# 1/length of q as the exponential's scale, small rotary tables and a last stage in halves, in a kernel of three attention blocks on 8 cores

## The chip, the cores and the metric

The kernel runs on the 8 cores of one Trainium2 chip. Each core works alone on two of the sixteen sequences; nothing passes between cores. The metric is the device time of the slowest core in microseconds. The kernel before took 320.56 us (median of 3 runs, 320.23 to 320.74).

A core has five engines with a queue each: TensorE (PE: matrix products and transposes into PSUM), VectorE (DVE), ScalarE (ACT: activation functions and copies), GpSimd (POOL) and SyncE (SP, which here only starts DMAs). An engine works off its queue strictly in order, and waits at an instruction until the semaphores named there have been raised by the others.

## The reference

The input is 16 sequences of 512 tokens with 128 features. A residual block with causal attention (16 heads of 8, 4 groups of keys) comes first, then a local-attention transformer of two layers (8 heads of 64, windows of 64 tokens), and a last normalisation. What matters here, cut from the reference:

```python
# causal attention: rotary turn of q and k, pairs of columns
re = xe * cos - xo * sin;  ro = xe * sin + xo * cos
# local layers, for each of two
h = shift_token(x); q, k, v = split(h @ wqkv)
q = l2norm(q) * qs                      # q / |q| per token and head
k = l2norm(k) * ksc
q, k = rotary_xpos(q, k)                # cos, sin, and a scale by position
sim = einsum(q * 8, k)                  # each window sees itself and the one before
attn = softmax(where(mask, -max, sim))
x = x + attn_out @ wo
h = layernorm(shift_token(x)); a, g = split(h @ w1 + b1)
x = x + (a * gelu(g)) @ w2 + b2
```

The whole is wrapped in a normalised residual: x + norm(block(norm(x))), which gives the last stage its mean, variance and final addition. Because q/|q| differs from q by one number per token and head, and the scores are linear in q, softmax(scores/|q|) can be had from scores of the unscaled q.

## The kernel before

A sequence's 512 tokens lie as four tiles of 128 tokens. Every stage is a small function ("task") called with a layer, a sequence (0 or 1) and an argument, which may be a tile, a pair of heads or a head. One table, ORDER, lists all 1099 tasks of the program with the PSUM bank that each fills; every engine walks the same list and emits its own tasks in that sequence. So ORDER sets the queue of each engine, and also who does a copy: a task with the ending `_v` is done by VectorE, the same task without it by ScalarE or GpSimd. Two double banks (pa, pb) and four single banks (s0 to s3) go round; a task that fills a bank waits until the bank's last reader is done.

The course of a sequence is: load x; statistics and projection; rotary turn (`causal_rope_cos` on GpSimd, `causal_rope_sin` on VectorE); packing and transposes; scores, row maxima, transposed scores, exponentials, masking on GpSimd (`causal_select`), values; division, output projection, two normalisations. Then for each layer: `project_qk` (six products per tile); `square` on ScalarE and `square_sums` on VectorE for the lengths; `rope` (three products from PSUM, L995 to L997) and `rope_add` (L529); `limit` (L1001); `seed` (a start value for 1/length by logarithm and exponential); `newton` (three small operations that end in `rs`, L346 to L348); `scale` (L540), which multiplies each half, q (even numbers) and k (odd), by `rs`; transposes `turn_q` and `turn_k` and their copies; `scores` (L1329); `row_max` (L1009); `exp` (L788, one activation per tile with its sum); `invert` and `weigh` (L545); transposed weights, `values`, `out`. A normalisation and the gated feed-forward part follow (`gate`, `gelu`, `hidden`, `product`, `down`). The second layer's `down` leaves the tokens on the partitions, and the last stage is `last_variance`, `last_seed`, `last_rstd`, `last_finish` (L1127, L1133), `last_store`.

The two sequences are interleaved: while one is in its attention, which is TensorE's work, the other is in its projection and rotary stage, which is VectorE's.

## Time and profile before

| what | value |
|---|---|
| median of 3 runs | 320.56 us (320.23 to 320.74) |
| the profiled execution | 321.25 us; span of its slowest core 319.5 us |
| spans of the 8 cores | 311.9 to 319.5 us, mean granted TensorE clock 0.957 to 0.977 |
| TensorE busy | 277.3 us (87%) |
| VectorE busy | 268.9 us (84%) |
| ScalarE busy | 188.5 us (59%) |
| GpSimd busy | 138.3 us (43%) |
| read from memory, written | 5.88 MB, 0.52 MB |

The profile is one execution on its slowest core. Busy time is the time in which an engine has an instruction under way; TensorE's is pipelined, so that a busy TensorE isn't one at its peak. The granted clock is TensorE's, as a share of full speed. In a row of the timeline stand the start, the duration, the engine, the line of the kernel, the operation, what is written and read, a count, and in brackets the idle time before it with what ended it; neighbours of one line are merged, and a merged row's time is from the first start to the last end.

### The profile page before, as it was taken

What the parts mean: (1) busy time and instruction counts of PE and PEld (TensorE: products, weight loads), DVE (VectorE), ACT (ScalarE), POOL (GpSimd) and SP (SyncE); (2) the same over time, 40 slices, a digit from 0 to 9 for tenths busy, and PEclk for the clock granted to TensorE, in tenths of its full rate; (3) what the DMA queues carried; (4) which work ended last, traced back from release to release, by engine and by line L of the source; (5) the groups of instructions that cost most, each with busy time, mean ns of one, the idle gap of its engine ahead of it and who ended that gap; (6) DMA issues with size and microseconds to landing.
All of it is one profiled execution on the core that took longest, in us unless ns stands there. A gap on an engine that the chain in (4) does not pass through costs nothing.

```text
span 319.5 us, 6680 instructions; the slowest of 8 cores (311.9 to 319.5 us)
## 1 busy us (share of the span) xinstructions
PE 277.3 (87%) x2438; PEld 189.5 (59%) x2438; DVE 268.9 (84%) x559; ACT 188.5 (59%) x519; POOL 138.3 (43%) x262
## 2 busy tenths in 40 slices
PE   2549999999999995898998999998787789999980
PEld 1537766676655662865756766455565567675750
DVE  4698999779688999989999886789999999475746
ACT  2131776537567983359768895362576579865430
POOL 6130063354347496902977341006798862130000
PEclk9966999999999999599999999999799999999995
DMA  4595000000000000003122000000040500000002
GB/s 95 168 250 225 2 1 3 2 0 0 2 3 0 1 2 0 0 3 64 54 50 67 2 3 2 0 2 1 0 115 2 117 1 4 2 3 1 0 2 66
DMA packets 4832, 10.51 MB, mean 33 GB/s; under 512 B 448, under 2 KB 3264, under 8 KB 4544
## 3 DMA queue, kind: packets, MB, share of 16 engines
q1 hardware_dynamic: 4800, 10.08, 11.9%
q8 instruction: 20, 0.33, 0.4%
q14 instruction: 12, 0.10, 0.1%
HBM read 5.88 MB, written 0.52 MB: 20 GB/s over the span
## 4 chain that ended last, share of the span: by engine, by line
PE 55%; DVE 25%; issue 5%; ACT 4%; POOL 3%; DVEq 0%; ACTq 0%
PE psum L1201 8%; PE psum L1223 6%; PE psum L1378 6%; PE psum L1236 5%; PE psum L1153 5%; PE psum L1351 4%; DVE local_own L995 4%; PE psum L1360 4%; PE psum L1339 4%; DVE ss L977 3%; PE psum L1204 2%; ACT local_own L788 2%; DVE local_own L540 2%; DVE crossed_qk L996 2%; PE psum L1329 2%
## 5 line engine op out<-in xcount | busy, mean ns | idle before, releaser
L721 ACT ACTIVATE causal_own<-psum 128x512 f32<-128x512 f32 x80 | 43.7, 602 | 21.5 <-PE psum L1223 21.0
L913 DVE TENSOR_REDUCE causal_own<-psum 128x2 f32<-128x768 f32 (+3 forms) x44 | 48.1, 1123 | 6.4 <-PE psum L1204 6.0
L788 ACT ACTIVATE local_own<-psum,neg_max 128x128 f32<-128x128 f32 x128 | 45.4, 386 | 8.9 <-DVE neg_max L1009 8.8
L529 POOL TENSOR_TENSOR local_own<-local_own,crossed_qk 128x512 f32<-128x512 f32 x28 | 36.4, 1316 | 27.3 <-DVE crossed_qk L997 27.3
L545 POOL TENSOR_TENSOR local_own<-local_own,rden 128x512 f32<-128x512 f32 x20 | 23.5, 1187 | 42.8 <-DVE rden L1062 42.8
L611 POOL TENSOR_TENSOR idle<-idle 128x1 f32<-128x1 f32 x80 | 16.8, 211 | 54.2 <-ACT causal_own L721 54.1
L540 POOL TENSOR_TENSOR local_own<-local_own,rs 128x512 f32<-128x512 f32 x25 | 29.2, 1189 | 7.6 <-DVE rs L348 6.6
L1201 PE MATMUL psum<-causal_kT,causal_qT 128*128 128x256 f32 (+3 forms) x128 | 31.7, 356 | 0.0
L1153 PE MATMUL psum<-ident,causal_own 128*128 128x128 f32 x120 | 21.0, 311 | 11.7 <-DVE causal_own L906 5.8
L1223 PE MATMUL psum<-causal_qmT,causal_kT 128*128 128x384 f32 (+3 forms) x128 | 31.1, 348 | 0.0
L633 POOL TENSOR_SCALAR_AFFINE_SELECT causal_own<-causal_own 128x256 f32<-128x256 f32 (+1 forms) x80 | 28.9, 362 | 0.0
L788 ACT ACTIVATION_READ_ACCUMULATOR local_own<-psum,neg_max 128x1 f32 x128 | 28.8, 225 | 0.0
L1281 PE MATMUL psum<-w_high,h_high 128*128 128x512 f32 x48 | 22.3, 465 | 5.9 <-DVE crossed_qk L997 2.3
L1223 PEld LDWEIGHTS psum<-causal_qmT,causal_kT 128*128 128x128 f32 x128 | 19.9, 189 | 10.3 <-issue 6.6
L763 ACT ACTIVATE sq<-psum 128x1024 f32<-128x1024 f32 x16 | 16.4, 1026 | 14.3 <-PE psum L1283 13.9
L1153 PEld LDWEIGHTS psum<-ident,causal_own 128*128 128x128 f32 x120 | 15.6, 160 | 15.5 <-DVE causal_own L906 6.3
L1009 DVE TENSOR_REDUCE neg_max<-psum 128x8 f32<-128x1024 f32 x16 | 19.5, 1217 | 5.1 <-PE psum L1329 5.0
L1304 PE MATMUL psum<-ident,local_own 128*128 128x128 f32 x128 | 19.4, 296 | 4.7 <-POOL local_own L540 2.6
L1236 PE MATMUL psum<-causal_own 128*32 128x384 f32 (+3 forms) x256 | 23.2, 443 | 0.0
L1378 PE MATMUL psum<-local_own,w_centred 128*128 128x512 f32 (+1 forms) x48 | 23.1, 597 | 0.1
L695 ACT COPY local_own<-psum 128x512 f32<-128x512 f32 x28 | 16.1, 601 | 10.7 <-PE psum L1339 6.3
L1201 PEld LDWEIGHTS psum<-causal_kT,causal_qT 128*128 128x128 f32 x128 | 18.8, 197 | 5.0 <-issue 3.5
(154 smaller groups left out, 612.2 us busy)
## 6 DMA issues: line engine op xcount, KB each, us to landing
local_own<-local_own SPq DMA_DIRECT2D x4, 512.0 KB, 4.4
ffn<-local_ffn SPq DMA_DIRECT2D x2, 793.5 KB, 14.0
w_raw<-local_w SPq DMA_DIRECT2D x2, 768.0 KB, 12.6
local_own<-local_own SPq DMA_DIRECT2D x4, 384.0 KB, 5.6
tabs<-tab SPq DMA_DIRECT2D x2, 512.0 KB, 13.1
x<-x SPq DMA_DIRECT2D x2, 256.0 KB, 5.4
out<-local_own SPq DMA_DIRECT2D x4, 128.0 KB, 1.9
cos<-cos SPq DMA_DIRECT2D x1, 320.0 KB, 7.8
```

The source lines that it names most:

```text
L529: eng.tensor_tensor(qk[b][:, i, which], qk[b][:, i, which], crossed_of(i, l, b)[:, which], ALU.add).then_inc(roped[on_vector("rope_add", n ...
L540: eng.tensor_tensor(a, a, factor, ALU.mult).then_inc(scaled[on_vector("scale", n, l, b)], 1)
L545: eng.tensor_tensor(probs[b][:, h % 4], probs[b][:, h % 4], rden[b][:, h, :].rearrange("p (i a) -> p i a", a=1).to_broadcast([P, TT, P]), ...
L633: pool.affine_select(out=a, in_=a, compare_op=ALU.is_ge, fill=0.0, base=0, pattern=[[0, len(columns)], [1, P]], channel_multiplier=-1).the ...
L721: act.activation(probs_c[b][:, f % SLOTS], bank, ACT.Exp, scale=SCALE1).then_inc(read, 1)
L788: last = act.activation(probs[b][:, h % 4, i, :], bank[:, a, i * P:(i + 1) * P], ACT.Exp, bias=neg_max[b][:, h, i:i + 1], accum_out=sums[b ...
L913: dve.tensor_reduce(qpack[b][:, i, js[0]:js[-1] + 1, two, NEG_MAX].rearrange("p j g -> p g j"), bank[:, :, 0:len(js) * w].rearrange("p g ( ...
L1153: last = pe.transpose(bank[:, t * P:(t + 1) * P], src(t), ident[:])
L1201: pe.matmul(bank[:, a, n * w:(n + 1) * w], qT_c[b][:, j, i * P:(i + 1) * P], kT_c[b][:, 2 * a + gp, 0:w], start=(n == 0), stop=False, skip ...
L1223: last = pe.matmul(bank[:, col:col + T - s * P], kT_c[b][:, g, s * P:(s + 1) * P], qmT[b][:, j % 2, s * P:T], start=True, stop=True)
L1236: last = pe.matmul(bank_of[which][ROWS * g:ROWS * (g + 1), s * P:T], v_c[b][:, s, g, :], probs_c[b][:, slot, col:col + T - s * P], start=( ...
L1378: pe.matmul(bank[0:r, :], w1c[:, l, half, c * P:c * P + r], h2[b], start=True, stop=True).then_inc(full, 1)
```

## The change

- **1/length of q.** The multiplications of the q halves are gone: 16 of the 32 `scale` tasks. `turn_q` waits for `rope_add` instead of `scale`. The row maxima are first taken raw, then multiplied by `rs` in a new small operation on VectorE, which waits for the first by a semaphore and for `newton`. Each exponential of the local layers gets a tile of one number per row as its scale, beside the bias that it had.
- **Rotary tables.** The tables of the causal block hold one head (8 columns) instead of twenty; they are read repeated along the heads. cos and sin are 16 KB each instead of 320.
- **The last stage.** Its PSUM tiles lie in the two banks of a double bank instead of one single bank; the last chunk of `down` is a task of its own for each half (`last_down`), and statistics, start value and root are made per half. The finish of each half waits by a step counter.
- **Order.** ORDER is written anew throughout, 1091 tasks. Some tasks change their engine:

| task | on VectorE | on the other engine |
|---|---|---|
| scale (k alone after) | 7, now 2 | 25, now 14 (GpSimd) |
| rope_add | 4, now 3 | 28, now 29 (GpSimd) |
| weigh | 12, now 10 | 20, now 22 (GpSimd) |
| causal_copy_o | 4, now 0 | 4, now 8 (ScalarE) |
| copy_v | 5, now 1 | 11, now 15 (ScalarE) |
| copy_q | 5, now 2 | 11, now 14 (ScalarE) |
| copy_k | 2, now 5 | 14, now 11 (ScalarE) |
| copy_o | 6, now 8 | 10, now 8 (ScalarE) |
| copy_p | 14, now 13 | 18, now 19 (ScalarE) |

The core of the diff:

```diff
-    lay = lambda a: np.tile(a, (1, QK1 // DH1)).reshape(TT, P, QK1).transpose(1, 0, 2).astype(np.float32)
+    lay = lambda a: a.reshape(TT, P, DH1).transpose(1, 0, 2).astype(np.float32)
...
-                cols = PARTS[part]
-                pool.tensor_tensor(turned[b][:, :, cols], qkv[b][:, :, cols], cos[:, :, cols], ALU.mult).then_inc(rope_step[b][part], 1)
+                heads_of = lambda a: a[b][:, :, PARTS[part]].rearrange("p i (n d) -> p i n d", d=DH1)
+                of = heads_of(qkv)
+                pool.tensor_tensor(heads_of(turned), of, cos[:].rearrange("p i (a d) -> p i a d", a=1).to_broadcast([P, TT, of.shape[2], DH1]),
+                                   ALU.mult).then_inc(rope_step[b][part], 1)
...
                     last = act.activation(probs[b][:, h % 4, i, :], bank[:, a, i * P:(i + 1) * P], ACT.Exp,
-                                          bias=neg_max[b][:, h, i:i + 1], accum_out=sums[b][:, h, i:i + 1])
+                                          bias=neg_max[b][:, h, i:i + 1],
+                                          scale=rs[b][:, i * 2 * HEADS + h:i * 2 * HEADS + h + 1], accum_out=sums[b][:, h, i:i + 1])
...
-                dve.tensor_reduce(neg_max[b][:, 2 * p:2 * p + 2, :], bank.rearrange("p a (i k) -> p a i k", i=TT),
-                                  AX, ALU.max, negate=True).then_inc(maxed, 1)
+                two = slice(2 * p, 2 * p + 2)
+                dve.tensor_reduce(raw_max[b][:, two, :], bank.rearrange("p a (i k) -> p a i k", i=TT), AX, ALU.max, negate=True).then_inc(row_maxed, 1)
+                dve.wait_ge(row_maxed, plan.count("row_max", p, l, b))
+                dve.wait_ge(dve_step, plan.steps_done("newton", 0, l, b))
+                dve.tensor_tensor(neg_max[b][:, two, :], raw_max[b][:, two, :],
+                                  rs[b].rearrange("p (i x h) -> p x h i", x=2, h=HEADS)[:, 0, two, :], ALU.mult).then_inc(maxed, 1)
...
-                until(pe, scaled, "scale", 2 * i, l, b)
+                until(pe, roped, "rope_add", 2 * i, l, b)
...
+            def last_variance(l, b, half):
+                step = steps(dve, "last_variance", half, l, b)
+                if half:
+                    to_read(dve, "down", 0, DEPTH - 1, b)
+                else:
+                    dve.wait_ge(first_down[b], 1)
+                which, _ = flow.at("down", 0, DEPTH - 1, b)
+                two = slice(2 * half, 2 * half + 2)
+                statistics(step, stats[b][:, two], mv[b][:, two], var4[b][:, two], lambda t: last_tile(which, 2 * half + t))
...
+            def last_down(l, b, half):
...
+                for t in range(2 * half, 2 * half + 2):
+                    last = pe.matmul(last_tile(which, t), hid[b][r, c, t * P:(t + 1) * P], w2(l, c)[r], start=False, stop=True,
+                                     skip_group_check=True)
+                last.then_inc(filled[which] if half else first_down[b], 1)
...
 ORDER = """
-newton:0:0:0 ... scale_v:2:0:0 rope_add_v:6:0:0 ... scale_v:0:0:0 scale_v:4:0:0 rope_add:5:0:0 scale:1:0:0 scale:3:0:0
+newton:0:0:0 ... rope_add:4:0:0 scale:5:0:0 turn_q:0:0:0:s1 turn_q:1:0:0:s2 ... scale:3:0:0 scale:1:0:0 ... rope:3:0:0
```

What moves on VectorE's queue, at three places. The first is layer 0 of sequence 0, from the small operations that end in `rs` (1/length) to the output bias of the other sequence's causal block (`causal_bo_sb`); `local_own<-local_own,rs` is the multiplication by 1/length, `rden_c` the causal division. Before:

```order
L348 SCALAR_TENSOR_TENSOR rs<-tmp,seeds 128x64
L921 RECIPROCAL rden_c<-psum 128x16
L922 TENSOR_TENSOR causal_own<-psum,rden_c 128x16x8
L921 RECIPROCAL rden_c<-psum 128x16
L922 TENSOR_TENSOR causal_own<-psum,rden_c 128x16x8
L540 TENSOR_TENSOR local_own<-local_own,rs 128x512
L529 TENSOR_TENSOR local_own<-local_own,crossed_qk 128x512
L540 TENSOR_TENSOR local_own<-local_own,rs 128x512 x2
L928 TENSOR_TENSOR causal_own<-psum,causal_bo_sb 128x512
```

and now:

```order
L532 TENSOR_TENSOR local_own<-local_own,crossed_qk 128x512
L345 TENSOR_TENSOR tmp<-seeds 128x64
L346 SCALAR_TENSOR_TENSOR tmp<-tmp,ss 128x64
L347 SCALAR_TENSOR_TENSOR rs<-tmp,seeds 128x64
L931 RECIPROCAL rden_c<-psum 128x16
L932 TENSOR_TENSOR causal_own<-psum,rden_c 128x16x8
L931 RECIPROCAL rden_c<-psum 128x16
L932 TENSOR_TENSOR causal_own<-psum,rden_c 128x16x8
L1005 TENSOR_TENSOR local_own<-psum,tabs 128x1024
L1006 TENSOR_TENSOR crossed_qk<-psum,tabs 128x16x32
L1007 TENSOR_TENSOR crossed_qk<-psum,tabs 128x16x32
L938 TENSOR_TENSOR causal_own<-psum,causal_bo_sb 128x512
```

The three multiplications are gone, one addition stands ahead of 1/length, and the last tile's rotary step, which stood ahead of it, now stands behind.

The second place is layer 1, behind 1/length of sequence 1; `neg_max` are the row maxima of sequence 0, `rden` marks the weighing of the probabilities. Before:

```order
L348 SCALAR_TENSOR_TENSOR rs<-tmp,seeds 128x64
L1009 TENSOR_REDUCE neg_max<-psum 128x8
L540 TENSOR_TENSOR local_own<-local_own,rs 128x512 x2
L1028 COPY local_own<-psum 128x4x128
L1009 TENSOR_REDUCE neg_max<-psum 128x8
L1024 COPY local_own<-psum 128x4x128
L1062 RECIPROCAL rden<-sums 128x8
L1024 COPY local_own<-psum 128x4x128
L545 TENSOR_TENSOR local_own<-local_own,rden 128x512 x2
```

and now:

```order
L347 SCALAR_TENSOR_TENSOR rs<-tmp,seeds 128x64
L1020 TENSOR_REDUCE raw_max<-psum 128x8
L1023 TENSOR_TENSOR neg_max<-raw_max,rs 128x8
L543 TENSOR_TENSOR local_own<-local_own,rs 128x512
L1020 TENSOR_REDUCE raw_max<-psum 128x8
L1023 TENSOR_TENSOR neg_max<-raw_max,rs 128x8
L1042 COPY local_own<-psum 128x4x128 x2
L1076 RECIPROCAL rden<-sums 128x8
L1042 COPY local_own<-psum 128x4x128
```

One multiplication by 1/length is left of two, each row maximum is followed by its small multiplication, and the two weighings have gone to GpSimd.

The third place is the end of VectorE's queue, from the last statistics of sequence 1. Before:

```order
L838 BN_STATS stats<-psum 128x6 x4
L840 MEMSET pause 128x1
L842 BN_AGGR mv<-stats 128x2 x4
L844 TENSOR_SCALAR var_1<-mv 128x4
L1127 TENSOR_SCALAR local_own<-psum,mv,rstd_0 128x128 x2
L1133 TENSOR_TENSOR local_own<-local_own,x 128x256
L1127 TENSOR_SCALAR local_own<-psum,mv,rstd_0 128x128 x2
L1133 TENSOR_TENSOR local_own<-local_own,x 128x256
L346 TENSOR_TENSOR tmp_1<-seed_1 128x4
```

and now:

```order
L846 BN_STATS stats<-psum 128x6 x2
L848 MEMSET pause 128x1
L850 BN_AGGR mv<-stats 128x2 x2
L852 TENSOR_SCALAR var_1<-mv 128x2
L345 TENSOR_TENSOR tmp_1<-seed_1 128x2
L346 SCALAR_TENSOR_TENSOR tmp_1<-tmp_1,var_1 128x2
L347 SCALAR_TENSOR_TENSOR rstd_1<-tmp_1,seed_1 128x2
L345 TENSOR_TENSOR tmp_1<-seed_1 128x2
L346 SCALAR_TENSOR_TENSOR tmp_1<-tmp_1,var_1 128x2
L347 SCALAR_TENSOR_TENSOR rstd_1<-tmp_1,seed_1 128x2
L1148 TENSOR_SCALAR local_own<-psum,mv,rstd_0 128x128 x2
L1151 TENSOR_TENSOR local_own<-local_own,x 128x256
```

The statistics shown are those of the second half. The finishing blocks of sequence 0, which stood between statistics and root of sequence 1, now stand behind both roots.

## Rows read from the trace of the kernel before

**Rows 1.** The page: busy time, and the chain by line

```profile
PE 277.3 (87%) x2438; PEld 189.5 (59%) x2438; DVE 268.9 (84%) x559; ACT 188.5 (59%) x519; POOL 138.3 (43%) x262
...
PE psum L1201 8%; PE psum L1223 6%; PE psum L1378 6%; PE psum L1236 5%; PE psum L1153 5%; PE psum L1351 4%; DVE local_own L995 4%; PE psum L1360 4%; PE psum L1339 4%; DVE ss L977 3%; PE psum L1204 2%; ACT local_own L788 2%; DVE local_own L540 2%; DVE crossed_qk L996 2%; PE psum L1329 2%
```

**Rows 2.** Busy time by stage: PE, PEld, DVE, ACT, POOL; granted clock, DMA share, GB/s

```profile
0.00:25.00 25.00, 10.58 (x46) 9.20 (x47) 16.89 (x66) 5.81 (x12) 9.52 (x28) 0.88 0.67 177
25.00:110.00 85.00, 84.88 (x631) 56.30 (x630) 73.69 (x142) 52.42 (x99) 32.47 (x131) 0.97 0.05 19
```

**Rows 3.** Busy time by stage, the local layers

```profile
122.00:141.00 19.00, 14.67 (x125) 10.86 (x121) 17.80 (x48) 6.83 (x17) 10.90 (x9) 0.82 0.00 1
141.00:176.00 35.00, 31.50 (x317) 22.99 (x321) 33.44 (x55) 27.15 (x95) 21.64 (x18) 1.00 0.23 54
...
249.00:262.00 13.00, 9.63 (x146) 7.09 (x139) 13.00 (x17) 9.02 (x47) 11.76 (x10) 1.00 0.22 54
262.00:300.00 38.00, 37.98 (x500) 26.53 (x496) 26.14 (x62) 28.75 (x108) 6.66 (x6) 1.00 0.01 2
```

**Rows 4.** Timeline of VectorE, 9 to 17 us

```profile
9.31 0.29 DVE L838 BATCH_NORM_STATS2 stats<-x 128x6 f32<-128x128 f32 x1 [2.79 <-issue]
...
12.32 0.74 DVE L872 SCALAR_TENSOR_TENSOR causal_own<-psum,rstd,causal_bias_sb 128x192 f32<-128x192 f32 x2 [0.94 <-DMA causal_bias_sb<-causal_b]
...
14.66 2.37 DVE L882 TENSOR_TENSOR causal_own<-causal_own,sin 128x64 f32<-128x64 f32 x4 [0.35 <-DMA sin<-sin]
```

**Rows 5.** DMA issues: what, KB each, median us from issue to landing

```profile
sin<-sin SPq DMA_DIRECT2D x1, 320.0 KB, 11.2
...
causal_bias_sb<-causal_b SPq DMA_DIRECT2D x1, 96.0 KB, 9.9
```

**Rows 6.** Timeline, 122 to 134 us and 225.9 us

```profile
122.10 2.73 DVE L1001 TENSOR_SCALAR ss<-ss 128x64 f32<-128x64 f32 x1
122.28 2.51 POOL L529 TENSOR_TENSOR local_own<-local_own,crossed_qk 128x512 f32<-128x512 f32 x2
...
128.84 0.71 DVE L540 TENSOR_TENSOR local_own<-local_own,rs 128x512 f32<-128x512 f32 x1
...
130.92 2.97 DVE L540 TENSOR_TENSOR local_own<-local_own,rs 128x512 f32<-128x512 f32 x2
...
225.93 0.24 DVE L1001 TENSOR_SCALAR ss<-ss 128x64 f32<-128x64 f32 x1
```

**Rows 7.** Groups by line and shape: busy us, mean ns of one, idle before

```profile
L540 POOL TENSOR_TENSOR local_own<-local_own,rs 128x512 f32<-128x512 f32 x25 | 29.2, 1189 | 7.6 <-DVE rs L348 6.6 <-DVE local_own L529 0.6
...
L529 DVE TENSOR_TENSOR local_own<-local_own,crossed_qk 128x512 f32<-128x512 f32 x4 | 4.9, 1240 | 0.0
...
L1032 DVE COPY local_own<-psum 128x512 f32<-128x512 f32 x5 | 3.3, 683 | 0.0
L1062 DVE RECIPROCAL rden<-sums 128x8 f32<-128x8 f32 x16 | 3.1, 196 | 1.8 <-ACT local_own L788 1.6
```

**Rows 8.** Timeline of VectorE, 249 to 262 us

```profile
255.42 2.56 DVE L545 TENSOR_TENSOR local_own<-local_own,rden 128x512 f32<-128x512 f32 x2
```

**Rows 9.** Timeline of ScalarE, 19 to 27 us

```profile
19.03 2.42 ACT L709 ACTIVATE causal_kT<-psum,in_group 128x512 fp32r<-128x512 f32 x4 [7.28 <-PE psum L1153]
...
25.45 1.07 ACT L695 CAST causal_qT<-psum 128x512 fp32r<-128x512 f32 x2 [1.54 <-PE psum L1153]
```

**Rows 10.** Timeline of the tail, 304 to 318 us

```profile
304.10 0.69 ACT L808 ACTIVATE local_own<-psum,bias 128x512 f32<-128x512 f32 x1 [1.03 <-PE psum L1378]
...
305.65 1.28 ACT L678 ACT_TABLE_LOAD   x1
...
308.52 0.75 DVE L1096 SCALAR_TENSOR_TENSOR local_own<-psum,bias,local_own 85x512 f32<-85x512 f32 x1 [1.89 <-PE psum L1378]
...
310.62 0.89 DVE L838 BATCH_NORM_STATS2 stats<-psum 128x6 f32<-128x128 f32 x4
...
316.82 0.42 DVE L1133 TENSOR_TENSOR local_own<-local_own,x 128x256 f32<-128x256 f32 x1
```

393 lines of the change are left out of this document (200 added, 193 removed).

## The prediction

> **What bounds the kernel now.** I read the page's first two sections, then the busy time by stage, then the chain of waits, then the timeline at the places where the chain leaves TensorE. The page gives TensorE 277.3 us of 319.5 and VectorE 268.9 [rows 1]; the stages show that they take turns. From 25 to 110 us and from 262 to 300 us TensorE is never idle while VectorE has slack [rows 2, 3]: there only a shorter TensorE queue helps, and this change takes nothing off it. From 122 to 176 us and from 228 to 262 us (projection, rotary, scaling and first softmax of each layer) VectorE is the full one, 13.00 of 13.00 us from 249 to 262 [rows 3], and the chain runs over it. The start is bound by loads: both engines idle before 9.3 us until the second sequence's x lands [rows 4]. The tail is a chain of short operations. So VectorE time is worth something in a quarter of the span, and saved loads only in the first 15 us.
>
> **The start (tables of 16 KB instead of 320 KB each, and order).** The bias took 9.9 us and sin 11.2 us to land [rows 5], with x and cos under way beside them. With 2 x 304 KB less, x and bias land earlier. Bound above: VectorE's three idle times, 2.79 + 0.94 + 0.35 = 4.1 us [rows 4]. Bound below: 0, if x lands as before. I take 2.5 less 0.5, since the new order puts a second start value on ScalarE ahead of the one waited for and three small operations on VectorE ahead of the first bias: **-2.0**. What follows is a full TensorE, which moves up as a block. The broadcast of the table (repeated along the heads) keeps the element counts of the products, so I cost it at nothing; if the four-level pattern were slower, the two rotary stretches, 2.4 us each [rows 4], would show it.
>
> **Layer 0, first sequence.** A multiplication by 1/length of one 128x512 half costs VectorE 0.71 us alone and 1.5 beside GpSimd's [rows 6]. Three go here: 0.71 + 2.97 = 3.7 us. One rotary addition comes to VectorE, +1.24 [rows 7], and the last rotary step moves behind the three small operations that make 1/length, where GpSimd's queue (four factors for k instead of five in all) has four other pieces to do. A further item: the limiting of the squares took 2.73 us beside a GpSimd addition, 0.24 us elsewhere [rows 6]. In the new order a GpSimd addition may again stand beside it, so I take 1.0 of the 2.5. Sum: -3.7 + 1.24 - 1.0 = **-3.4**; bounds -4.9 (all of the 2.5) and 0 (GpSimd's additions, 1.3 each, are late in its place).
>
> Here a rule is weighed. The limiting waits while GpSimd's addition runs, and a scaling beside GpSimd's takes 1.5 us instead of 0.71 [rows 6]. The Trainium skill (SBUF — State Buffer, "SBUF: two separate sides") says that VectorE with two SBUF inputs and a GpSimd operation that reads SBUF take a shared port pair in turn, for a whole instruction. The trace agrees with it in these rows. The rule also speaks against the change, because the new multiplication of the row maxima has two SBUF inputs; what it would do here is the rival below.
>
> **Layer 0, second sequence (140.8 to 176.5 us, between two first row maxima).** On VectorE the stretch loses one scaling (1.5), two rotary additions (2.5), four copies of v (2.7), one of q and one of p (1.4), gains two copies of k (1.35; a copy is 0.68, an addition 1.24 [rows 7]), two weighings (2.56 for two beside GpSimd [rows 8]) and three new multiplications. That of 128x8 numbers isn't in the trace; the nearest is the reciprocal of the same shape, 0.196 us [rows 7], and I take 0.2 with its wait. Sum -8.1 + 3.9 + 0.6 = -3.6. TensorE has only 3.5 us of idle time in 35 [rows 3] and ScalarE takes the v copies, so I pass on **-3.0** (bounds -3.6 and 0).
>
> **Layer 1.** Until the second 1/length VectorE's list is the same; nothing is won there, though TensorE gets its q tiles before their factor is known. From 249 to 262 us it loses a scaling (1.5), two weighings (2.56 [rows 8]) and, net, one copy (0.7), and gains four small multiplications (0.8): -3.9. TensorE was busy 9.63 of those 13 us, and then full [rows 3], so of this I take **-2.5** (bounds -3.9 and 0).
>
> **The exponential's scale as a tile.** The kernel before has it in one place: four copies with a factor per partition took 2.42 us with 0.69 for one, so (2.42 - 0.69) / 3 = 0.58 from start to start, against 1.07 - 0.59 = 0.48 for plain copies of the same size [rows 9]. That is 0.10 us for each of 128 exponentials, 12.8 us on ScalarE. It is 59% busy [rows 1], so most is hidden behind TensorE; on the chain the exponentials hold 2% of the span [rows 1], 6.4 us, at 0.34 a piece with the read of its sum (386 and 225 ns, overlapping) some 19 pieces: **+2.0**. Bounds 0 and +12.8. The new multiplication delays each first exponential by 0.2; in the stretches where TensorE is full other heads cover it.
>
> **The tail.** The last two matmul groups now free the first half of the tiles about 0.5 us sooner. Before, VectorE needed 6.6 us from the last statistics (310.62) to the last addition's end (317.24) [rows 10]: 1.51 of statistics, two finishing blocks of 1.1 under the wait for the start value, 0.55 for the root, two more blocks. Now the statistics come in halves (1.05 each by the same rows, 2.1), the root twice (1.1), and all four blocks follow (4.5): 7.7 and a short wait, 7.9. Less 0.5: **+0.8**. Two more loads of a function table (1.28 us each [rows 10]) go ahead of the last gelu; in the kernel before 3.7 us lie between the end of the second to last gelu and the last product, and 1.28 + 0.4 + 1.28 + 0.69 (two loads, a start value at two operations of 0.2, a gelu) is 3.65, so they just fit. If they don't, up to 2.6 more; bounds -0.5 and +3.4.
>
> **Sum:** -2.0 - 3.4 - 3.0 - 2.5 + 2.0 + 0.8 = -8.1 us. The profiled execution took 321.25 us (a span of 319.5 and 1.75 around it), so that one would take 313.15; it lay 0.7 us above the median of the runs, 320.56, and from the median I forecast **312.5 us**. Its own range is 309.5 to 316.
>
> **Rivals.**
> (a) VectorE's time comes through in full: all bounds on the good side in the four stretches (4.1 + 4.9 + 3.6 + 3.9 = 16.5) with +2.8 for exponentials and tail, 306.9. For it: VectorE is 98% busy there [rows 3], and less idling lifts the granted clock, 0.82 from 122 to 141 us. Against: in the last three of these stretches VectorE would give back 12.4 us, and TensorE idles there for only 4.3 + 3.5 + 3.4 = 11.2 [rows 3].
> (b) Only the start and the first sequence gain; TensorE eats the rest: -2.0 - 3.4 + 2.8, 318. For it: 262 to 300 us TensorE is full.
> (c) Slower: the order of the causal stage. All 85 us are full on TensorE at clock 0.97 [rows 2], the whole list there is new, and the four copies of the values' output go from VectorE to ScalarE, behind the exponentials in its queue. The place is TensorE's queue from 25 to 110 us. If it came to idle there as it does from 122 to 141 us (4.3 of 19, 23% [rows 3]) on half of the stretch, 42 x 0.23 = 9.8 us would be lost: 322.3. It decides from 8.1 us of new idle time. Against: ScalarE has 33 us free there.
> (d) Slower: the small multiplication waits for GpSimd. If each of the 16 found GpSimd in a 1.19 us operation [rows 7], they would take 16 x 1.19 = 19 us, of which about nine fall in full VectorE stretches: +10.7, so 323. It decides from 0.9 us a piece. Against: GpSimd is busy 6.66 us of 38 from 262 to 300. The page named above is the one whose rule gives this time.
> (e) The scale per row costs ScalarE nothing or isn't hidden at all: inside the bounds of its term, no case of its own.
>
> **How the numbers follow.** Forecast 0.55, (a) 0.16, (b) 0.14, (c) 0.10, (d) 0.05. The range 305.5 to 319.5 holds the forecast, (b) and most of (a). Within 0.2% (0.6 us, what a measurement here can just tell from no change) lies only the end of (b): 0.05. Faster by more 0.81, slower by more 0.14, which is (c), (d) and little else.
>
> **What would show it.** Start: x of the second sequence before 8 us and the rotary product before 13 us. Layer 0: no factor product on VectorE between 1/length and the output's bias, and the first row maximum of sequence 0 some 5 us sooner; of sequence 1 some 8 us sooner. Exponentials 0.44 us from start to start, ScalarE at 65% or more. Small multiplications near 0.2 us; a mean above 0.6 would mean (d). TensorE idle by over 5 us from 25 to 110 would mean (c). Tail: from the last statistics to the last addition 7.5 to 8 us. The forecast is wrong if the causal stage moves by more than the start does.

## The result and the profile after

The changed kernel took 323.63 us (median of 4 runs, 323.09 to 325.64) beside 320.65 us for the kernel before: a ratio of 1.0113, 95% interval 1.0084 to 1.0143. It is 1.1% slower, where 312.5 us and a gain were forecast. In a second comparison, on another chip, it was 1.0137 [1.0103, 1.017].

VectorE was relieved as planned, and ScalarE took on work: it is 64% busy, where 65% or more was forecast. The page of the kernel after, to be held against [rows 1] (busy time, then the chain that ended last, then the groups of the exponential and of the row maximum; their columns are busy us and mean ns of one):

```profile
span 321.4 us, 6703 instructions; the slowest of 8 cores (318.8 to 321.4 us)
PE 280.8 (87%) x2438; PEld 188.2 (59%) x2438; DVE 259.6 (81%) x572; ACT 205.9 (64%) x532; POOL 128.3 (40%) x254
DVE 35%; PE 34%; ACT 14%; issue 8%; POOL 2%; DVEq 0%; ACTq 0%; POOLq 0%
...
L793 ACT ACTIVATE local_own<-psum,neg_max,rs 128x128 f32<-128x128 f32 x128 | 57.4, 497 | 6.4 <-DVE neg_max L1023 4.5
L793 ACT ACTIVATION_READ_ACCUMULATOR local_own<-psum,neg_max,rs 128x1 f32 x128 | 31.1, 243 | 0.0
L1020 DVE TENSOR_REDUCE raw_max<-psum 128x8 f32<-128x1024 f32 x16 | 19.6, 1222 | 6.7 <-PE psum L1348 6.6
```

VectorE is 9.3 us less busy than in [rows 1], ScalarE 17.4 us more, and the exponentials now hold the first place in the chain by line (8%; in [rows 1] it was 2%). The busy time by stage shows which engine filled up. Columns: stretch, its length, then busy us and instructions of PE, PEld, DVE, ACT, POOL, and the granted clock, DMA share and rate:

```profile
25.00:110.00 85.00, 83.56 (x622) 54.06 (x622) 71.20 (x134) 53.15 (x100) 32.64 (x134) 0.99 0.01 2
122.00:141.00 19.00, 16.07 (x165) 12.17 (x166) 17.30 (x61) 11.13 (x34) 8.15 (x8) 1.00 0.01 1
141.00:176.00 35.00, 31.04 (x341) 21.80 (x340) 28.96 (x47) 30.40 (x98) 20.26 (x16) 1.00 0.23 54
173.00:190.00 17.00, 15.93 (x269) 11.41 (x268) 12.98 (x33) 16.89 (x71) 6.32 (x6) 1.00 0.01 2
249.00:262.00 13.00, 10.64 (x128) 8.27 (x130) 10.78 (x17) 10.39 (x46) 7.59 (x7) 0.74 0.43 103
262.00:300.00 38.00, 37.06 (x482) 24.99 (x478) 26.81 (x67) 28.99 (x103) 9.75 (x8) 1.00 0.01 2
```

From 249 to 262 us VectorE came down from full [rows 3] to 10.78 of 13, but from 173 to 190 us ScalarE is busy 16.89 us of 17. TensorE, full before, idles 0.94 us of the 38 after 262.

**A ruler for the comparisons.** Which task ends when is no measure between two orders: an order can bring one result forward and push others back. Three points behind which both orders have done nearly the same work give a better one: the first product with the sin table, the first and the third time that 1/length is made (layer 0 and layer 1, sequence 0), and the last addition. In the kernel after (start, length, engine, line):

```profile
12.85 1.83 DVE L892 TENSOR_TENSOR causal_own<-causal_own,sin 128x256 f32<-128x256 f32 x2
...
124.75 0.23 DVE L347 SCALAR_TENSOR_TENSOR rs<-tmp,seeds 128x64 f32<-128x64 f32 x1
...
226.82 0.23 DVE L347 SCALAR_TENSOR_TENSOR rs<-tmp,seeds 128x64 f32<-128x64 f32 x1
...
318.63 0.43 DVE L1151 TENSOR_TENSOR local_own<-local_own,x 128x256 f32<-128x256 f32 x1
```

The differences are 111.90 us (causal stage), 102.07 (layer 0) and 91.81 (layer 1 and tail). In the kernel before they are 112.93, 100.13 and 89.10. So, on the slowest core of each run, the causal stage is 1.0 us shorter, layer 0 1.9 longer, layer 1 with the tail 2.7 longer, together +3.6 us; the measured ratio says +3.6 too. (For the kernels below the two agree within 1.0 us, except e4 with 1.4 and n1 with 2.3.) The moment at which the ruler begins is not in it: over the 20 profiles of this study it scattered from 12.81 to 14.66 us with the big tables and from 11.97 to 15.16 with the small ones.

All kernels of this study by this ruler, each read on the slowest core of its profiled execution, with their measured ratios:

| kernel | 1st us | causal | layer 0 | layer 1, tail | ratio to before [95%] |
|---|---|---|---|---|---|
| before | 14.66 | 112.93 | 100.13 | 89.10 | 1 |
| after | 12.85 | 111.90 | 102.07 | 91.81 | 1.0113 [1.0084, 1.0143] |
| e1 tables alone | 12.76 | 113.20 | 100.16 | 89.17 | 0.9981 [0.9952, 1.0009] |
| e2 halves alone | 13.42 | 112.85 | 100.12 | 90.22 | 1.0022 [1.0000, 1.0045] |
| e3 q's factor as scale alone | 12.85 | 112.50 | 102.87 | 90.69 | 1.0098 [1.0065, 1.0131] |
| e4 all parts, order before | 12.43 | 112.32 | 102.77 | 91.89 | 1.0106 [1.0072, 1.0140] |
| g3 neither tile nor small product | 13.58 | 112.70 | 97.45 | 85.68 | 0.9796 [0.9772, 0.9820] |
| g2 small product only | 13.20 | 112.59 | 99.13 | 87.26 | 0.9898 [0.9878, 0.9918] |
| g1 tile only | 12.81 | 112.50 | 101.37 | 89.80 | 1.0046 [1.0026, 1.0066] |
| g4 before, plus tile | 13.93 | 113.30 | 103.72 | 91.71 | 1.0190 [1.0157, 1.0222] |
| h1 after, no tile | 13.30 | 112.17 | 99.35 | 91.03 | 1.0029 [1.0003, 1.0054] |
| h2 after, neither | 15.16 | 112.31 | 98.69 | 89.96 | 0.9953 [0.9930, 0.9975] |
| m1 tile in layer 1, seq. 0 | 14.01 | 112.15 | 100.13 | 89.86 | 1.0011 [0.9986, 1.0036] |
| m2 tile in seq. 0 | 12.50 | 112.20 | 101.25 | 91.12 | 1.0064 [1.0040, 1.0088] |
| x4 after again | 11.97 | 111.92 | 102.08 | 91.74 | 1.0137 [1.0103, 1.0170] |
| x1 new order, then old | 13.54 | 111.98 | 102.44 | 91.89 | 1.0137 [1.0111, 1.0163] |
| x2 old order, then new | 13.63 | 111.46 | 104.77 | 91.81 | 1.0195 [1.0170, 1.0220] |
| x3 feed-forward as before | 12.57 | 112.06 | 102.58 | 91.81 | 1.0144 [1.0117, 1.0172] |
| n1 scale, copies moved | 12.09 | 112.83 | 103.51 | 93.28 | 1.0161 [1.0136, 1.0186] |
| n2 q multiplied, copies moved | 14.90 | 112.95 | 102.16 | 90.18 | 1.0099 [1.0069, 1.0129] |

On the slowest cores, kernels that share order and instructions in a stretch agree to 0.15 us in the last two columns (e1 with before, x4 with after; in the last column also e4 with x1, and x2 and x3 with after). In the causal column they don't: e1, e4, m1, m2, x2, n1 and n2 have the same instructions and order up to the first root, and lie between 111.46 and 113.20 us. A difference under 1.7 us can't be read there.

**The slowest core and the seven others.** The slowest core sets the measured time, but it isn't like all the others, and the same traces hold all eight. In the kernel before, layer 0 takes 100.11 to 100.16 us on the eight cores and the last column 89.00 to 89.19; the causal stage goes from 109.04 to 113.16. In the kernel after, the causal stage takes 111.70 to 112.02, layer 0 102.03 to 102.15, and the last column falls into two groups: 91.67 to 91.81 us on cores 1, 2, 3 and 6, whose granted TensorE clock from 246 to 262 us is 0.79, and 89.44 to 89.56 on the other four, where it is 0.89 or 1.00. x4, the same kernel on another chip, has one core at 0.79 with 91.74 and seven at 0.89 or 1.00 with 89.45 to 89.57. So 2.2 of the 2.7 us that the slowest core loses in layer 1 and the tail are lost only where the clock is low, and the 1.9 of layer 0 everywhere. Whether the low clock makes the stretch long, or both have one cause, no run here tests.

### The profile page after: what moved, and what is told of

The parts are those of the page before. It is cut to its first block, busy times and chain, and to the rows that moved or that the text cites. A ratio compares the mean times of both kernels' runs of the same rounds, so it can differ in the third digit from the quotient of the medians.

```text
span 321.4 us, 6703 instructions; the slowest of 8 cores (318.8 to 321.4 us)
## 1 busy us (share of the span) xinstructions
PE 280.8 (87%) x2438; PEld 188.2 (59%) x2438; DVE 259.6 (81%) x572; ACT 205.9 (64%) x532; POOL 128.3 (40%) x254
## 4 chain that ended last, share of the span: by engine, by line
DVE 35%; PE 34%; ACT 14%; issue 8%; POOL 2%; DVEq 0%; ACTq 0%; POOLq 0%
ACT local_own L793 8%; DVE local_own L1005 5%; PE psum L1220 5%; PE psum L1242 4%; DVE ss L987 4%; PE psum L1255 4%; DVE causal_own L923 3%; PE psum L1397 3%; PE psum L1370 3%; PE psum L1358 2%; PE psum L1172 2%; DVE raw_max L1020 2%; DVE crossed_qk L1007 2%; DVE crossed_qk L1006 2%; ACT sq L768 2%
## 5 line engine op out<-in xcount | busy, mean ns | idle before, releaser
L793 ACT ACTIVATE local_own<-psum,neg_max,rs 128x128 f32<-128x128 f32 x128 | 57.4, 497 | 6.4 <-DVE neg_max L1023 4.5
L548 POOL TENSOR_TENSOR local_own<-local_own,rden 128x512 f32<-128x512 f32 x22 | 26.2, 1201 | 50.7 <-DVE rden L1076 50.7
L1220 PE MATMUL psum<-causal_kT,causal_qT 128*128 128x384 f32 (+3 forms) x128 | 31.2, 353 | 1.8 <-ACT causal_kT L714 1.0
L1242 PE MATMUL psum<-causal_qmT,causal_kT 128*128 128x512 f32 (+3 forms) x128 | 32.1, 350 | 0.3 <-ACT causal_own L726 0.2
L793 ACT ACTIVATION_READ_ACCUMULATOR local_own<-psum,neg_max,rs 128x1 f32 x128 | 31.1, 243 | 0.0
L638 POOL TENSOR_SCALAR_AFFINE_SELECT causal_own<-causal_own 128x256 f32<-128x256 f32 (+1 forms) x80 | 29.9, 374 | 0.0
L1020 DVE TENSOR_REDUCE raw_max<-psum 128x8 f32<-128x1024 f32 x16 | 19.6, 1222 | 6.7 <-PE psum L1348 6.6
L1255 PE MATMUL psum<-causal_own 128*32 128x512 f32 (+3 forms) x256 | 23.4, 444 | 0.6 <-POOL causal_own L638 0.6
L987 DVE TENSOR_REDUCE ss<-sq 128x16 f32<-128x1024 f32 x16 | 19.4, 1212 | 1.7 <-ACT sq L768 1.5
L1323 PEld LDWEIGHTS psum<-ident,local_own 128*128 128x128 f32 x128 | 15.6, 149 | 8.7 <-DVE local_own L543 3.0
```

The lines of the kernel that those rows point to most:

```text
L638: pool.affine_select(out=a, in_=a, compare_op=ALU.is_ge, fill=0.0, base=0, pattern=[[0, len(columns)], [1, P]], channel_multiplier=-1).the ...
L793: last = act.activation(probs[b][:, h % 4, i, :], bank[:, a, i * P:(i + 1) * P], ACT.Exp, bias=neg_max[b][:, h, i:i + 1], scale=rs[b][:, i ...
L987: dve.tensor_reduce(ss[b][:, i * 16:(i + 1) * 16], sq[:].rearrange("p x (h d) -> p (x h) d", d=DH), AX, ALU.add).then_inc(ss_made, 1)
L1220: pe.matmul(bank[:, a, n * w:(n + 1) * w], qT_c[b][:, j, i * P:(i + 1) * P], kT_c[b][:, 2 * a + gp, 0:w], start=(n == 0), stop=False, skip ...
L1242: last = pe.matmul(bank[:, col:col + T - s * P], kT_c[b][:, g, s * P:(s + 1) * P], qmT[b][:, j % 2, s * P:T], start=True, stop=True)
L1255: last = pe.matmul(bank_of[which][ROWS * g:ROWS * (g + 1), s * P:T], v_c[b][:, s, g, :], probs_c[b][:, slot, col:col + T - s * P], start=( ...
```

## The experiments

### One part at a time: e1, e2, e3, e4

Theory 1: the scale tile (a number per row, read by each exponential) makes it longer, and ScalarE, not VectorE, then sets the pace. Theory 2: the new order loses. Theory 3: the halves do. The edits take the parts of the change one by one, with the order before (e3 and e4 drop the 16 multiplications of q from it, e2 and e4 put the statistics of the second half behind those of the first).

```diff
 e1: only
+    lay = lambda a: a.reshape(TT, P, DH1).transpose(1, 0, 2).astype(np.float32)
 e2: only last_down, last_variance/last_seed/last_rstd per half
 e3: only
+                                          scale=rs[b][:, i * 2 * HEADS + h:i * 2 * HEADS + h + 1], ...
+                dve.tensor_tensor(neg_max[b][:, two, :], raw_max[b][:, two, :], ...
+                until(pe, roped, "rope_add", 2 * i, l, b)
 e4: e1 + e2 + e3
```

Expected of e1: 

> The kernel before with one part of the change: the small rotary tables, the order and the rest as before. Theory 1 (the per-row scale made each exponential about 0.11 us longer, and ScalarE's chain took up what VectorE saved) and theory 2 (the new order lost it, in the causal stage and in layer 0's feed-forward) both expect a gain here, as neither the scale nor the new order is in it: the first rotary product came 1.8 us sooner in the changed kernel, so 317.5 to 320 us. Slower than 320.7 would say that the table reads by rows themselves (VectorE's and GpSimd's products are of other shapes) cost more than the shorter transfer gives, and would be against both.

Expected of e2: 

> The kernel before with the last stage of the last layer in halves of columns, everything else in the order before and no further table load of ScalarE. Theory 3 (the halves themselves lose: more instructions in a tail in which they stand in a row) expects 321.5 to 322.5 us, as the tail of the changed kernel was 1.5 us longer from the last residual to the end. Theories 1 and 2 expect 320.2 to 321.0: the tail's loss is in the order and its table loads.

Expected of e3: 

> The kernel before with the factor 1/length of q as the exponential's scale per row alone, q's multiplication left out, order and rest as before. Theory 1: each of 128 exponentials takes 0.49 us instead of 0.39; where ScalarE's chain sets the pace the saved VectorE time brings nothing: 321 to 325 us. Theory 2: the exponentials' longer time is mostly hidden and VectorE's saving of some 1.2 us for each multiplication stays: 313 to 318 us.

Expected of e4: 

> All three parts of the change, but the order of the kernel before (less the tasks that are gone); against the changed kernel at 1.0113 of before it differs by the new order alone. Theory 1: 1.005 to 1.02, as the changed kernel. Theory 2: 0.975 to 0.99, as 4.7 us lost in the causal stage, 2.3 in layer 0's feed-forward and 1.5 in the tail come back. In the causal stage the two can be read apart: under theory 2 its stretch from the first scores to the last output bias is as long as before (64.6 us), under theory 1 it may be longer through other causes.

Measured: e1 0.9981, e2 1.0022, e3 1.0098, e4 1.0106. The factor's part alone carries the whole loss; tables and halves are each at the edge of what can be measured, and cancel. The four numbers fit theory 1 (e2 too: 320.9 us, in the range of theories 1 and 2 and below that of theory 3). With the old order the three parts are as slow as with the new one (e4), so the order isn't needed for the loss; whether the new one loses something of its own is asked below. e1 came out at 319.8 us, inside what was expected, but with an interval that includes no gain at all.

### The factor's part taken to pieces: g1 to g4

A second rival came up: the small multiplication between the row maximum and the exponential (theory 5), or that the saved multiplications bring nothing in this order (theory 6). g1, g2 and g3 leave out the factor 1/length of q; where a tile or a product stays, it is of ones.

```diff
 g3: e3 without either
 g1: g3 and
+                                          scale=flat[:, i * 2 * HEADS + h:i * 2 * HEADS + h + 1], ...
 g2: g3 and
+                dve.tensor_tensor(neg_max[b][:, two, :], raw_max[b][:, two, :],
+                                  flat.rearrange("p (i x h) -> p x h i", x=2, h=HEADS)[:, 0, two, :], ALU.mult)
 g4: the kernel before, q multiplied, and the scale line of g1
```

Expected of g3: 

> The kernel before with q's multiplication by 1/length left out and nothing in its place: no scale tile in the exponential, no small multiplication after the row maximum. It leaves out the factor 1/length of q altogether. It shows what VectorE's and GpSimd's saved multiplications are worth by themselves in the order before. Theory 1 (the tile's longer exponentials took the gain) expects 315.5 to 318.5 us, ratio 0.985 to 0.994. Theory 5 (the small multiplication between maximum and exponential took it) expects the same. Theory 6 (in this order the saved multiplications bring nothing, whatever stands in their place) expects 0.998 to 1.002.

Expected of g1: 

> As the kernel with q's multiplication left out and nothing in its place, but each exponential reads a scale per row from a tile of ones; no small multiplication. It leaves out the factor 1/length of q. The run with q's factor as the scale alone measured 1.0098. Theory 1: nearly as much, 1.004 to 1.009, with exponentials of 0.45 to 0.50 us instead of 0.39. Theory 5: 0.985 to 0.994, the tile costs nothing on the path.

Expected of g2: 

> As the kernel with q's multiplication left out and nothing in its place, but with the small multiplication of the row maxima (by ones) on VectorE; the exponential's scale is a constant. It leaves out the factor 1/length of q. Theory 1: at most 16 times 0.25 us more than with neither, 0.988 to 0.998. Theory 5: 1.004 to 1.009.

Expected of g4: 

> The kernel before, q multiplied as before, with one thing added: each of the 128 local exponentials reads its scale per row from a tile of ones instead of taking the constant. The output is as before. Theory 1: slower by what the tile costs on the path, 1.010 to 1.025 (three to seven us: the changed kernel lost between 2.7 and 3.5 us in each layer's attention). Theory 5 and theory 6: 1.000 to 1.004.

Measured, in us of 320 (ratio times 320): neither -6.5; the small product +3.3 on top; the tile +8.0 on top of neither, +6.4 on top of the small product (e3 less g2), +6.1 on top of the kernel before. g3 gained more than any theory had put on it (0.985 to 0.994), so theory 6 falls; g1 and g4 lie where theory 1 had them, so the tile costs what it said. Theory 5 is right for a third: the small product costs 3.3 us, or 0.2 for each of the sixteen on average. I had expected up to 16 times 0.25.

Why the tile isn't hidden is read from the kernel before and from g4, which differ in the tile alone. One stretch of layer 1's softmax, in the kernel before (first the busy times as above, then the chain of waits by line and the share of each):

```profile
262.00:284.00 22.00, 22.00 (x344) 15.79 (x339) 15.34 (x25) 20.17 (x95) 5.93 (x6) 1.00 0.01 3
by line: PE psum L1339 26.3%; PE psum L1360 23.1%; PE psum L1351 22.2%; PE psum L1329 18.8%; PE psum L1326 8.3%; PE psum L1153 1.6%
```

Nearly the same work in g4 (the third root comes 3.2 us later, and the stretch shown is 3 us longer), the chain, two exponentials with their start times, and for comparison two of the kernel before (L788):

```profile
265.00:290.00 25.00, 22.62 (x348) 15.79 (x349) 15.86 (x27) 24.43 (x99) 6.10 (x7) 1.00 0.01 2
by line: ACT local_own L791 67.8%; ACT local_own L696 11.3%; PE psum L1344 6.2%; POOL local_own L546 6.2%; issue 4.7%; PE psum L1356 3.0%; DVE rden L1067 0.9%
...
252.85 0.46 ACT L791 ACTIVATE local_own<-psum,neg_max,flat 128x128 f32<-128x128 f32 x1 [2.59 <-DVE neg_max L1014]
253.21 0.19 ACT L791 ACTIVATION_READ_ACCUMULATOR local_own<-psum,neg_max,flat 128x1 f32 x1
253.30 0.45 ACT L791 ACTIVATE local_own<-psum,neg_max,flat 128x128 f32<-128x128 f32 x1
...
249.62 0.37 ACT L788 ACTIVATE local_own<-psum,neg_max 128x128 f32<-128x128 f32 x1 [2.59 <-DVE neg_max L1009]
249.97 0.36 ACT L788 ACTIVATE local_own<-psum,neg_max 128x128 f32<-128x128 f32 x1
```

Before, TensorE is the full engine and the chain is all its own, but ScalarE is right behind it: 20.17 of 22 us. With the tile an exponential takes 0.44 to 0.45 us from start to start instead of 0.34 to 0.35. With 41 exponentials starting in those 22 us, ScalarE gets 41 x 0.095 = 3.9 us more and had 1.8 free: it becomes the full engine, 24.43 of 25, two thirds of the chain are exponentials, and by this estimate 2.1 us more are due in this stretch alone. The last column of the table has 2.6 between before and g4, and so have most of their other cores. That a full ScalarE is what passes the tile's time on is argued from these figures; a direct test (n1) follows and doesn't bear it out. The Trainium skill (ScalarE: Activation LUTs, "What ACT_TABLE_LOAD costs") puts about 93 ns on each per-partition operand of an activation. This case's traces agree with it: 0.095 us.

The small product, in g2 (VectorE with the GpSimd instruction that lies beside it, and the exponential that waits):

```profile
245.64 1.22 DVE L1019 TENSOR_REDUCE raw_max<-psum 128x8 f32<-128x1024 f32 x1
245.75 2.04 POOL L548 TENSOR_TENSOR local_own<-local_own,rs 128x512 f32<-128x512 f32 x2 [1.92 <-DVE rs L355]
246.90 0.92 DVE L1022 TENSOR_TENSOR neg_max<-raw_max,flat 128x8 f32<-128x8 f32 x1
247.75 0.68 DVE L548 TENSOR_TENSOR local_own<-local_own,rs 128x512 f32<-128x512 f32 x1
247.86 0.37 ACT L796 ACTIVATE local_own<-psum,neg_max 128x128 f32<-128x128 f32 x1 [2.96 <-DVE neg_max L1022]
```

Twelve of the sixteen take 0.17 us and four 0.51 or 0.92, 4.9 us together, so not all of their time reaches the end. This one begins beside a GpSimd multiplication of k and ends as that does (246.90 + 0.92 = 247.82, 245.75 + 2.04 = 247.79). Here the exponential starts 1.00 us after the end of the row maximum; in g3, without the product, 0.04.

### The new order without tile and product: h1, h2

Expected of h1: 

> The changed kernel in its own order, but the exponential's scale is a constant again; the small multiplication of the row maxima stays (by ones). It leaves out the factor 1/length of q. Theory 1 (now with measured prices: the tile 2.5 to 3.0% in the order before) expects that the tile costs the new order about as much, so 0.983 to 0.990. Theory 2 (the new order itself also lost time) expects 0.990 to 1.000: the order before with the same two things measured 0.9898, and the tables and halves add between -0.2 and +0.2%; above that the new order loses.

Expected of h2: 

> The changed kernel in its own order with neither the scale tile nor the small multiplication. It leaves out the factor 1/length of q. In the order before this measured 0.9796. The forecast's sum without its terms for the scale would be 0.97. Theory 1: 0.970 to 0.980. Theory 2: 0.980 to 0.990.

h1 is the changed kernel with a constant scale and the product by ones, h2 has neither; both leave out the factor of q. Measured 1.0029 and 0.9953: on theory 2's side, and beyond what it expected in both. So the tile costs the new order 1.0113 - 1.0029 = 0.8% (2.7 us; against the second measurement of the changed kernel, 3.5), about half of its price in the order before. By the columns it is 2.7 us in layer 0, on every core, and 0.7 to 1.0 in layer 1 between cores of like clock. But without the tile the new order is 1.3 to 1.6% slower than the old one (g2, g3; tables and halves cancel). On the slowest cores most of that stands in the last column, 89.96 against 85.68 and 1.1 for the halves. There, in h2 from 226 to 262 us, TensorE's longest waits are these (engine and line, who is waited for, us, times, longest):

```profile
PE psum L1318 <- DVE local_own L543: 2.8, 1, 2.8
PE psum L1295 <- DVE h_low L982: 2.3, 1, 2.3
```

The transposes wait once for a scaling on VectorE, the projection once for the low part of h; in g3 no single wait of TensorE in that stretch is above 1.8 us. But these waits don't account for the loss: h2's core 2, whose clock is 1.00 from 246 to 262 us, has both of them (2.3 and 2.3 us), and its last column is 87.09 us, 0.3 above g3's 85.67 and 1.1. In h1 the three cores with clock 0.79 there have 91.00 to 91.05 us, the five with 0.89 or 1.00 have 88.33 to 88.81, against 88.4 for g2 and the halves. So in layer 1 the new order loses on some cores only, and what the slowest core waits for there stays open.

### Where the new order wins and loses: x1 to x4

```diff
 x1: new order to the end of layer 0's attention, then the order before
 x2: the order before to there, then the new one
 x3: the new order, but 23 tasks of layer 0's feed-forward as before
-... product:1:0:0 down:1:0:0 down:2:0:0 split_low:0:1:0 normalise:0:0:1
+split_low:0:1:0 gelu:2:0:0 gate:0:0:0:s2 ... normalise:0:0:1 down:2:0:0
```

Expected of x4: 

> The changed kernel once more, unchanged, as the yardstick on this chip for the three spliced orders. Both theories: 1.0113 within 0.3%.

Expected of x1: 

> All three parts of the change; the changed kernel's order up to the end of layer 0's attention, and from there the order before. In the traces the new order lost 2.3 us in layer 0's feed-forward and 1.4 us more than the old one in layer 1's attention, and 0.9 in the tail. Theory 2 (the new order gives back in its later part what it wins in layer 0's attention): 1.0113 less 3.3 to 4.5 us, so 0.997 to 1.002. Theory 7 (the differences in the traces are scatter of single executions, both orders are worth the same everywhere): 1.009 to 1.013.

Expected of x2: 

> The mirror image: all three parts, the order before up to the end of layer 0's attention and the new one from there. Theory 2: the order before measured 1.0106, and the new later part adds 3 to 4.5 us: 1.019 to 1.025. Theory 7: 1.009 to 1.013.

Expected of x3: 

> The changed kernel with 23 tasks of layer 0's feed-forward back in the order before (the stretch from its first matmul to the normalisation): the splitting of the next layer's weights on VectorE, 1.75 us, stands ahead of the feed-forward instead of between the root and the normalisation. Theory 2: 1.7 to 2.5 us less than the changed kernel, 1.0035 to 1.006. Theory 7: 1.009 to 1.013.

Measured: x4 1.0137, x1 1.0137, x2 1.0195, x3 1.0144. Theory 2 in this form is wrong; x1 and x3 lie just above what theory 7 (both orders are worth the same everywhere) expected, 1.009 to 1.013, and x2 well above it. I had read from milestones that layer 0's feed-forward lost 2.3 us in the new order, where the splitting of the weights (1.75 us on VectorE) stands between the root and the normalisation; with the old placing back, x3 gains nothing. That the residual of layer 0's sequence 1 had come 3 us sooner only because it was put ahead of other work of a full TensorE is my reading. Against e4 by the ruler's slowest cores, the new order is 0.7 us better in layer 0 and equal from there on (91.81 against 91.89), as long as the tile is in; the ratios, 1.0113 and 1.0137 against 1.0106, show no gain. On the cores whose clock stays at 0.89 or 1.00 the new order is 2.3 us better in the last column (89.44 to 89.57; e4 has 91.84 to 91.92 on seven cores and 90.71 on one), but the slowest core isn't among them. x2 came out where theory 2 had put it, but not where theory 2 had it lose: its last column is that of all the others, and the 2 to 2.7 us are in layer 0 (104.77), where the two orders meet. A junction of two orders seems to have its own price, and x1's and x3's (102.44 and 102.58 against 102.07) may hide a small gain.

### Two mixtures: m1, m2

Tile and small product only where the trace of e3 showed a gain, q multiplied elsewhere, with the small tables:

```diff
+BY_ROW = ((1, 0),)        # m2: ((0, 0), (1, 0))
+                                          scale=rs[b][:, ...] if (l, b) in BY_ROW else 1.0,
```

Expected of m1: 

> A candidate: the order before with small rotary tables; 1/length of q is the exponential's scale for sequence 0 of layer 1 alone (32 of the 128 exponentials, 4 small multiplications), elsewhere q is multiplied as before. In the run with the scale alone the stretch from the last root of layer 1's sequence 0 to its last row maximum came out 0.8 to 1.0 us shorter, and it was after that, in sequence 1, that 2.6 us were lost. Theory 1 expects 0.994 to 0.997. If the tile costs its 0.12 us on the path wherever it stands, 0.998 to 1.003.

Expected of m2: 

> A candidate as the one before, with the scale tile for sequence 0 of both layers (64 exponentials). In layer 0 the tile delayed the root of sequence 1 by 1.2 us when it was added alone, and the multiplications saved gave 0.5 us there and 2.2 later: theory 1 expects 0.993 to 0.999, and not more than 0.3% from the candidate with layer 1 alone. If the tile costs on the path wherever it stands, 1.000 to 1.006.

Measured 1.0011 and 1.0064. Theory 1's ranges are missed in both; the other branch, that the tile costs on the path wherever it stands, had 0.998 to 1.003 and 1.000 to 1.006, and that is where they lie, m2 at the upper edge. So tile and small product together cost time also where the trace had shown a gain, clear of the noise in m2 (1.0064 against e1's 0.9981). In m1 the first row maximum of layer 1 did begin 1.2 us sooner than in e1, counted from the ruler's third point, but its small product took 0.92 us, so that the exponentials were free 0.3 us sooner; at the third row maximum it was 0.1 sooner, and at the sixth 0.8 us late. Neither beats e1.

### Eight copies moved from ScalarE to VectorE: n1, n2

```diff
-copy_p:7:1:0 copy_p:1:1:1 copy_p:6:1:0 copy_p:2:1:1 copy_o:3:1:0 copy_p:7:0:0 copy_o:3:0:0 copy_o:0:0:1
+copy_p_v:7:1:0 copy_p_v:1:1:1 ... copy_o_v:0:0:1      (same places in the order)
```

Expected of n1: 

> 1/length of q as the exponential's scale in the order before, with the small tables, and eight copies out of PSUM (three in layer 0, five in layer 1) moved from ScalarE to VectorE, at the same places of the order. In the kernel with a flat scale tile ScalarE was busy 24.43 of 25 us from 265 to 290 us, VectorE 15.86. Theory 1 (ScalarE is the full engine there, and with the tile it sets the pace): 8 copies at 0.48 to 0.59 us leave it, most of that comes back: 1.0098 less 2.5 to 4 us, so 0.997 to 1.002. If what counts is the delay of each single exponential between a maximum and its transposes, not ScalarE's total, 1.006 to 1.010.

Expected of n2: 

> The control and a candidate: q multiplied as before, constant scale, small tables, and the same eight copies moved to VectorE. Without the tile ScalarE was busy 20.17 of 22 us from 262 to 284 us while TensorE was busy 22.00 of 22, so theory 1 expects little: 0.996 to 1.000, the tables' 0.998 and nothing more. If ScalarE was the limit there already, 0.988 to 0.994.

Measured 1.0161 and 1.0099: both kernels got slower, the control by 1.2% against e1, n1 by 0.6% against e3 (which has the big tables). Neither of the two ranges expected of n1 holds (0.997 to 1.002, and 1.006 to 1.010 if the delay of each single exponential is what counts), nor that of n2 (0.996 to 1.000). A copy on VectorE waits there for its transposes, and the row maxima and additions behind it wait with it. The chain of n2 from 262 to 286 us, where the kernel before had only TensorE:

```profile
by line: DVE local_own L1027 15.2%; DVE neg_max L1022 14.4%; PE psum L1364 13.8%; ACT local_own L799 11.2%; PE psum L1373 10.6%; PE psum L1352 9.6%; PE psum L1342 8.6%; DVE local_own L554 8.3%; PE psum L1339 3.2%; issue 3.0%; PE psum L1317 
```

So the pair doesn't decide how the tile acts. In layer 0 the move cost 2.0 us without the tile (n2 less e1) and 0.6 with it (n1 less e3), as theory 1 would have it; in layer 1 it is 1.0 and 2.6, the other way, but n1's other cores lie between 90.50 and 93.38 us there, so this last figure can't be relied on. ScalarE was relieved: from 262 to 286 us it is busy 18.46 us of 24 in n1 and 23.43 in e3. Yet 48% of n1's chain in that stretch are still exponentials (74% in e3). That ScalarE is full in g4 is shown by busy times and chain; that relieving it would bring the time back is not shown, and the rival, that each longer exponential delays those who wait for it whether ScalarE is full or not, stays open.

## Why the prediction was wrong

The forecast was -8.1 us and +3.6 came (by the ratio), a miss of 11.7 us. The largest share is the VectorE time in the layers: forecast -8.9 us, measured +0.8 (h1's +0.9 less 0.1 for tables and halves). The tile makes up 0.7 to 1.5 us of the rest, the start 1.4; the tail came out about as forecast. The signs given show where the gain went: the first row maximum of sequence 0 came 4.3 us sooner (5 forecast) and that of sequence 1 4.6 sooner (8 forecast), so the stretch between them, forecast to be 3.0 us shorter, was 0.3 shorter. By the third root the lead was 0.9 us, and the last addition began 1.8 us later than before.

- **The tile on the exponentials, forecast +2.0.** Its price for one instruction was right (0.095 us, 12 in all, read from [rows 9]); the part that shows was mis-sized. Measured +6.1 to +8.0 in the order before and +2.7 to +3.5 in the new one. The failed step is "it is 59% busy, so most is hidden": a mean over the span. The same view that gave [rows 3] shows ScalarE at 20.17 us of 22 from 262 to 284 with TensorE full, and 41 of the exponentials start there. (That the fullness is how the time gets through is argued, as said above; that it does get through is measured.) The 2% share in the chain said only that the exponentials weren't the bound yet, not how far they were from it.
- **The VectorE time in the layers, forecast -3.4 - 3.0 - 2.5 = -8.9**, the small products' 1.4 among it. In the order before, q's saved multiplications with the small products give -3.3 (g2). A third of the difference of 5.6 is the small product: 0.2 us was right as its usual length, but I let it cost seven times 0.2 and be covered elsewhere; together the sixteen cost 3.3 us. The other two thirds are that saved VectorE time came through at -6.5 (g3) instead of -10.3. In the new order the same two things come to +0.9 (h1, tables and halves in it), and that is the largest miss: the failed step is that I took the order as the bearer of the gain, stretch by stretch from VectorE's queue, and passed nearly all of it on to the end. The new order is 4 to 5 us longer than the old one where neither carries the tile (h1, h2 against g2, g3); which waits bring that about stays open, and the two named under h2 don't explain it.
- **The start, forecast -2.0.** Tables alone: -0.6 us, between -1.5 and +0.3. x and bias land sooner (4.3 and 7.3 us after issue, 5.4 and 9.9 before), but the first product moved by 1.8 us between two single executions whose like scatter over 3. [rows 4, 5] were one execution, the third latest of the 20.
- **The tail, forecast +0.8.** The halves alone cost +0.7 us by the ratio and +1.1 by the ruler, so the sum was right, though one of its steps was not. From the last statistics (311.35) to the end of the last addition (319.06) it took 7.7 us; 7.9 were forecast. The two table loads did fit: the last gelu ended at 309.53, the last product began at 309.79. What missed is the step that the last matmul groups free their tiles 0.5 us sooner: the last statistics began at 311.35, 0.7 us later than before. The last product waited for TensorE's group of 308.63 and began 1.3 us later than before (308.52 [rows 10]), though the last residual of layer 1 had come 0.3 us sooner; which matmuls stand in the way there wasn't tested.
- **The causal stage, rival (c):** not by its mechanism. TensorE is idle 1.4 us of 85 in the kernel after (0.1 in [rows 2]), far from 9.8, and on the slowest core the stage is 1.0 us shorter. The time of 322.3 was near the result by luck. But the kernel before has two cores with 109.04 and 109.73 us for that stage, and the kernel after none below 111.70, so that its order costs something there isn't ruled out.
- **Rival (d), the small product waiting for GpSimd:** its mean is 0.30 us in the kernel after, half of the 0.6 that was to mean it; in three of sixteen places there (0.72 to 0.98 us), and in four in g2, it does wait as described. The Trainium skill (SBUF — State Buffer, "SBUF: two separate sides") has VectorE with two SBUF inputs held up by a GpSimd instruction that reads SBUF, for its whole length. The rows of g2 above agree, 0.92 us where 0.17 is usual. The prediction counted the limiting of the squares [rows 6] among the rows that agree; it reads one tensor (`ss<-ss`), so it isn't of the kind with two SBUF inputs.
- **Rival (a) and the range.** VectorE is 96% busy in the three layer stretches of [rows 3], not 98%. The point at which the forecast was said to be wrong (the causal stage moving by more than the start: 1.0 against 1.8 us) wasn't the one that failed, and (e), the scale's price inside the bounds of its term, should have been a rival on the slow side: the bound of +12.8 stood in the text, but only 2.0 of it was counted against the gain.

## What to carry to other kernels

Before time is moved to an engine, look at its busy share in the stretch where the new work lies, not over the span: an engine at 92% under a full TensorE has 8% to give, and 41 additions of 0.1 us use that up twice. A tiny instruction between a reduction and the one who waits for it is easily put at nothing: here sixteen of them cost 3.3 us, half of what the sixteen large multiplications that they replace had given (6.5). And when two orders are compared, measure between points behind which the same work is done, read all cores and their granted clock beside the slowest, and build the parts with the old order first: that run (e4) told in one step that the new order carried nothing.

## What the runs showed beyond that

- Layer 0 and layer 1 of the same code and order agreed within 0.15 us between the slowest cores of single executions, while the moment of the first rotary product varied from 11.97 to 15.16 us and the causal stage by up to 1.7. Within one execution the cores can differ by more: 2.3 us in layer 1 of the kernel after, between cores with the granted clock at 0.79 and at 0.89 or 1.00 from 246 to 262 us.
- Tile and small product may overlap in part: 8.0 us and 3.3 alone, 9.7 together (e3 less g3). The difference of 1.6 us is no larger than the uncertainty of the four ratios in it.
- An order can hide a slower engine at a cost: the new one needs 2.7 to 3.5 us for the tile instead of 6.4 (e3 less g2), and is 4 to 5 us longer when there is nothing to hide. The best of the kernels that compute the reference is the one before with the small tables, 0.9981 [0.9952, 1.0009], which can't be told from the kernel before.
